# The attention offset mu: from the bias operand of the tanh to a product on TensorE

**Profiler page.** The page is one execution under the profiler, slowest core; times in us unless marked ns, Lnnn a source line. Parts: engine busy times, 40 slices in busy tenths (PEclk is TensorE's granted clock), DMA queues, the critical chain, the costliest instruction groups (busy, mean ns, idle before and its releaser), DMA issues.

```text
span 4549.8 us, 57558 instructions; the slowest of 8 cores (4535.4 to 4549.8 us)
## 1 busy us (share of the span) xinstructions
PE 3437.4 (76%) x14770; PEld 1189.8 (26%) x14770; DVE 3359.5 (74%) x4001; ACT 4092.8 (90%) x4275; POOL 216.3 (5%) x360
## 2 busy tenths in 40 slices
PE   5878777877888777877766777777777777787774
PEld 4543222422243222322222212111221122111112
DVE  5657777777777777677755887788788887777666
ACT  3459999899989999899986999999999999999980
POOL 1210000000010000000001000000000000000000
PEclk9778999799897998777687868976988688655557
DMA  7753333233332333333347111121112111211100
GB/s 222 230 182 117 93 103 101 88 112 104 100 122 75 94 103 102 113 109 107 110 133 136 62 45 44 43 82 43 45 45 81 42 45 42 73 45 45 45 30 23
DMA packets 235787, 402.30 MB, mean 88 GB/s; under 512 B 30162, under 2 KB 198098, under 8 KB 225748
## 3 DMA queue, kind: packets, MB, share of 16 engines
q1 hardware_dynamic: 210388, 318.90, 23.9%
q0 software_dynamic: 25088, 79.71, 5.8%
HBM read 335.58 MB, written 71.30 MB: 89 GB/s over the span
## 4 chain that ended last, share of the span: by engine, by line
ACT 65%; issue 17%; PE 9%; DVE 7%; DMA 1%; ACTq 1%; DVEq 0%; SPq 0%; POOL 0%; POOLq 0%
ACT tb L102 53%; ACT eb L102 10%; PE bg L93 3%; PE pj L93 3%; DVE wb L120 3%; PE op L93 1%; DVE stat L425 1%; PE sc L94 1%; ACTq L52 1%; PE trp L98 1%; PE sc L93 1%; ACT th L102 1%; DVE rt L116 0%; ACT xn L102 0%; DMA vxb<-vd 0%
## 5 line engine op out<-in xcount | busy, mean ns | idle before, releaser
L102 ACT ACTIVATE tb<-sc,mub 128x1024 bf16<-128x1024 f32 x2048 | 3334.4, 1670 | 124.8 <-PE sc L94 92.3
L102 ACT ACTIVATE eb<-sc 128x1024 bf16<-128x1024 f32 x2048 | 3203.9, 1584 | 0.0
L120 DVE SCALAR_TENSOR_TENSOR wb<-tb,eb 128x1024 bf16<-128x1024 bf16 x2048 | 2501.4, 1223 | 876.6 <-ACT eb L102 796.7
L94 PE MATMUL sc<-qt,kb 64*128 64x512 bf16 x4096 | 973.9, 462 | 882.8 <-ACT eb L102 878.2
L93 PE MATMUL op<-wb,vb 128*128 128x512 bf16 x4096 | 1582.1, 476 | 22.2 <-DVE s1b L106 20.3
L94 PEld LDWEIGHTS sc<-qt,kb 64*128 64x128 bf16 x4096 | 256.0, 96 | 1931.5 <-issue 1930.6
L93 PEld LDWEIGHTS op<-wb,vb 128*128 128x128 bf16 x4096 | 249.1, 103 | 652.2 <-issue 652.2
L93 PE MATMUL bg<-xnt,b_wk 128*128 128x512 bf16 x768 | 211.7, 386 | 0.0
L93 PE MATMUL bg<-b_wv,xnt 128*128 128x256 bf16 x1536 | 211.6, 276 | 0.0
L93 PEld LDWEIGHTS bg<-b_wv,xnt 128*128 128x128 bf16 x1536 | 152.4, 99 | 73.8 <-issue 6.5
L102 ACT ACTIVATE xn<-xb,rn,rs 128x1024 bf16<-128x1024 f32 x64 | 78.8, 1233 | 92.3 <-DVE rn L120 92.3
(11 more groups left out here) (158 smaller groups left out, 1904.1 us busy)
## 6 DMA issues: line engine op xcount, KB each, us to landing
vb<-vd SPq DMA_DIRECT2D x512, 192.0 KB, 2.4
kb<-ktd SPq DMA_DIRECT2D x512, 128.0 KB, 2.4
xnt<-xnd SPq DMA_DIRECT2D x48, 1024.0 KB, 5.9
xb<-xkv SPq DMA_DIRECT2D x64, 512.0 KB, 8.1
vd<-vev POOLq DMA_DIRECT2D x128, 192.0 KB, 3.8
vxb<-vd SPq DMA_DIRECT2D x128, 192.0 KB, 2.5
xnd<-xnt POOLq DMA_DIRECT2D x16, 1024.0 KB, 8.7
ktd<-kev POOLq DMA_DIRECT2D x128, 128.0 KB, 2.2
```

Of the source, the lines that this page charges most:

```text
L94: return lambda e: e.matmul(out, lhsT, rhs, start=start, stop=stop, tile_position=tp)
L102: return lambda e: e.activation(out, in_, func, **kw)
L120: return lambda e: e.scalar_tensor_tensor(out, a, s, b, op0=op0, op1=op1)
```

**Timings so far.**

| what | value |
|---|---|
| time, median of 3 runs (lowest to highest) | 4562.34 us (4553.93 to 4562.97) |
| the profiled execution's own time | 4551.35 us |
| its span, slowest core | 4549.8 us (cores 4535.4 to 4549.8) |
| mean granted TensorE clock, cores | 0.792 to 0.802 of full speed |
| PE busy | 3437.4 us, 76% of the span |
| PEld busy | 1189.8 us, 26% |
| DVE busy | 3359.5 us, 74% |
| ACT busy | 4092.8 us, 90% |

**Task.**

```python
def attention(x, Wq, bq, Wk, bk, Wv, bv, Wo, bo, mu):   # 16 heads of 64; x is 2 x 8192 x 1024
    q, k, v = split_heads(x @ Wq.T + bq), split_heads(x @ Wk.T + bk), split_heads(x @ Wv.T + bv)
    scores = einsum('bhqd,bhkd->bhqk', q, k) / 8
    scores = sigmoid(scores - mu) * exp(scores)
    scores = scores / sum(scores, axis=-1)
    return merge_heads(einsum('bhqk,bhkd->bhqd', scores, v)) @ Wo.T + bo

x = layernorm(x + attention(layernorm(x) * gamma + beta, ...))
x = layernorm(x + ffn(x, ...))      # token shift, r = sigmoid(..), k = relu(..)**2, r * (k @ Wv.T)
```

**Patch.** The 128x1024 tanh loses its bias operand `mub`. At the start VectorE builds `mu3`, whose rows 0 to 2 and 64 to 66 hold three BF16 parts of -8 mu, spread over 512 columns, and `onem`, all ones. In every slot TensorE first writes onem (3 rows) x mu3 (3 rows x 512) into each half of the score bank, and the scores are accumulated onto that. The factor that the exp gets from it is the same for all keys. The bias stays in the small tanh of the preceding row (`weights_x`).

```diff
+        mu3 = sb(big, "mu3", [128, 512], BF16)
+        onem = sb(big, "onem", [128, 128], BF16)
+        mc = [sb(big, f"mc{i}", [128, 1]) for i in range(3)]
+        mcb = sb(big, "mcb", [128, 1], BF16)
...
+        DVE.wait(tok_id)
+        DVE.run(lambda e: e.memset(onem[:], 1.0))
+        DVE.step(ts(mc[0][:], mu_sb[:], -8.0, None, AX.mult))
+        for i in range(3):
+            DVE.step(cp(mcb[:], mc[0][:]))
+            DVE.step(cp(mc[1][:], mcb[:]))
+            DVE.step(tt(mc[0][:], mc[0][:], mc[1][:], AX.subtract))
+            for r in (i, 64 + i):
+                if r == 0:
+                    DVE.step(tt(mc[2][:], mc[1][:], idf[:, r:r + 1], AX.mult))
+                else:
+                    DVE.step(stt(mc[2][:], mc[1][:], idf[:, r:r + 1], mc[2][:], AX.mult, AX.add))
+        tok_mu3 = DVE.step(cp(mu3[:], mc[2][:].to_broadcast([128, 512])))
...
             if n >= 2:
                 PE.wait((a2, n - 1))
+            PE.wait(tok_mu3)
+            for h in range(2):
+                r = slice(64 * h, 64 * h + 3)
+                PE.run(mm(sc[n % 2][:, 512 * h:512 * (h + 1)], onem[r, :], mu3[r, :],
+                          True, False, (64 * h, 0)))
             for h in range(2):
                 r = slice(64 * h, 64 * h + 64)
                 f = mm(sc[n % 2][:, 512 * h:512 * (h + 1)], kb[G % 4][r, 128 * j:128 * (j + 1)],
-                       qt[u % 2][r, :], True, True, (64 * h, 0))
+                       qt[u % 2][r, :], False, True, (64 * h, 0))
...
-            ACT.run(act(tb[n % 4][:], sc[n % 2][:], AF.Tanh, bias=mub[:], scale=0.0625))
+            ACT.run(act(tb[n % 4][:], sc[n % 2][:], AF.Tanh, scale=0.0625))
             ACT.sig(act(eb[n % 4][:], sc[n % 2][:], AF.Exp, scale=0.125), a2)
```

**Predicted.** The prediction took ScalarE's tanh and exp to set the pace in the attention slots. From 4562 us it took 190 off and added 40, 20 and 5, giving about 4437 us, range 4350 to 4555.

**After the run.** The kernel now needs 3.4% more time.

The changed kernel takes 4718.66 us (4699.77 to 4812.85, 4 runs) against 4558.47 us in the same session: a ratio of 1.0338, 95% interval 1.0304 to 1.0372. It is slower by some 160 us. In some executions, such as the one of 4812.85 us and two of the three with the products moved, the cores of one die run at a lower clock than usual and take longer, and the ratios compare only the others. The profiled execution took 4699.77 us, with a span of 4698.0 us on its slowest core.

A forecast was written before the change was run, and what follows sets the result against it.

The forecast's parts named there:

- gain of 190 us from the tanh: In the 2048 attention slots, dropping the tanh's bias operand saves 0.09 to 0.10 us each, 185 to 205 us off.
- 40 us for slots with projections: In some 830 slots with projections, TensorE comes near or over ScalarE's new pace, losing half of the gain.
- 20 us for slots at the lower clock: Added to the forecast time for attention slots where TensorE runs at the lower clock.
- 5 us for the start: At the kernel's start, about 25 small added VectorE steps cost perhaps 5 us.
- The overlap: In each slot, the two three-row products on TensorE were taken to overlap as the two score products do.
- the price: Per slot on TensorE, the two added products cost some 0.2 us at the full clock, some 0.4 at the lower.
- The way in which the prediction saw the time end slower: Products do not overlap; TensorE limits about 1,300 background-work slots, 0.25 us longer each: about 4820 us; chance of slower 0.14.
- roughly 0.8 us of slack: enough for 0.4: At the lower clock, the tanh waits in ScalarE for almost an exp after the scores, leaving room for the products.

**Why the prediction was wrong.**

The prediction was 4437 us, faster; measured were 4719 us, slower. Its sum was a gain of 190 us from the tanh, less 40 us for slots with projections, 20 us for slots at the lower clock and 5 us for the start.

- The gain was right. A tanh without the bias operand costs 0.92 us, where it cost 1.01. With the products left out and only the bias taken away the kernel took 4379.5 us against 4554.8, 175 us less, where 190 were forecast. The Trainium skill ("ScalarE: Activation LUTs", What ACT_TABLE_LOAD costs) states that each pointer operand, such as a bias column, adds about 93 ns to an activation; the trace agrees with 0.09 us.
- The overlap was right, the price too low. Two three-row products take 0.39 us at the full clock and 0.60 at the lower, as two score products do. But they were to add 0.2 us to TensorE's slot at the full clock and 0.4 at the lower, and they add 0.32 and 0.54: the scores begin some 0.10 us later behind them than they do behind products of 64 rows (0.22 us). The way in which the prediction saw the time end slower, products that do not overlap, is not what happened; that it would be TensorE that then sets the pace was right.
- The step that failed is "roughly 0.8 us of slack: enough for 0.4", which let the products at the lower clock cost next to nothing, and with it the 20 us for slots at the lower clock. That step compared the products with the wait between the exp's end and the next tanh. It never added up TensorE's own slot at that clock. Before, scores and values took some 1.5 us of 1.92 (317 us busy of 400 in the last stretch). The products add 0.54, which makes 2.05, over ScalarE's new 1.82 and over the old 1.92. The timeline row that the step read shows how little room there was: TensorE stood idle 0.34 us before the scores, and ScalarE's slot was to shrink by 0.10, so that not even the 0.4 fitted. With the products moved behind the value products, off that way from exp to tanh, a slot without background work still took 2.06 us. It was TensorE's time, not the latency.
- The second thing it missed is the clock. The prediction priced the products at either clock, but said nothing of what they would do to the clock itself. In the stretch around 1900 to 2300 us it fell from 0.73 to 0.57 and a slot went from 1.92 to 2.23 us; slots 768 to 1023, by the starts of their tanh, ran from 1869 to 2381 us before and from 1883 to 2474 after, 79 us longer. Without the products they took 490 us, at a clock of 0.80. That the clock falls with the products is shown; by what rule is not.
- The 40 us for projections were half of what it cost. Between 1500 and 1800 us, where the clock stayed at 0.92, half of the gain was indeed left: 161 slots fit where 158 had. But the whole of slots 0 to 767 took 1565 us, where it had taken 1545 and without the products took 1485: 80 us, more than the gain.
- By stretches, on the slowest core of one execution each, the products cost this much (from the starts of the tanh):

| slots, background work | before, us | without the products | the change | cost of the products | the change with 64 rows in place of 3 |
|---|---|---|---|---|---|
| 0 to 767, mostly projections | 1545 | 1485 | 1565 | 80 | 1478 |
| 768 to 1023, the preceding row | 512 | 490 | 591 | 102 | 488 |
| 1024 to 1791, mostly output projection and FFN | 1542 | 1484 | 1563 | 79 | 1478 |
| 1792 to 2047, none | 489 | 468 | 524 | 56 | 468 |

- The start cost nothing that shows: the added VectorE steps, 18 and not about 25, ran from 7.9 to 12.8 us, and the first tanh of the slots began at 318 us, before at 325.

The main cause of the measured outcome: the products cost 339 us (4719 with them, 4380 without), because where TensorE is granted the lower clock they make it the limit, and because the three-row products kept it busy without bringing it to the higher clock. Both are shown in the slots without background work, and with 64 rows the cost is gone in every stretch of the table. With 64 rows instead of 3 in the same products, with the same columns, the clock in the slots without background work was 1.00 instead of 0.50, and the kernel took 4359 us, 4.4% less than before. With three more matmuls of 128 rows in each of the last 192 slots the clock rose to 1.00 in most of them and a slot there fell from 2.05 to 1.82 us; the last of them on the slowest core ran at 0.81 and took 2.1. With 32 rows the kernel took 4494 us, with the gap of 0.10 us between products and scores as large as with 3. With 33 rows, which closed that gap, it took 4383 us, and the clock rose once more: the gap, with what it does to the clock, is the smaller, second part of the cost.

The Trainium skill ("TensorE: Matmul & The Clock Gate", What's actually happening) says that the clock follows how busy TensorE has been recently. By that the change should have raised it, and the time would have been near the 4359 to 4380 us of the runs in which the products cost nothing or were left out. This case does not bear that out if busy is read as the share of time: the clock was 0.50 at 99.6% busy (398.61 us of 400) with three rows, and 1.00 at 63% (250.07 of 400) with 64. Part of that lower share is the faster clock itself; but without the products, too, the clock was higher, 0.63, at a lower share, 76% (304.59 of 400).

**What to carry to other kernels.**

When work moves from one engine to another, add up the receiving engine's whole slot at the clock that the trace grants it there, stretch by stretch; slack on one wait says nothing of the sum. In this kernel a product on 3 rows took as long as one on 64, and the clock with it was lower than without it (0.50 against 0.63 in the slots without background work): when small constants go through TensorE, try the same columns on as many rows as the products next to them use, padded with zeros. A busy share near 100% beside a granted clock of half is a row to look for before adding anything.

**What the runs showed of the hardware that was not expected.**

- The granted clock rose with the rows of a product, though its columns stayed the same and the added rows were zero on one side: 3, 32, 33 and 64 rows gave 0.50, 0.63, 0.86 and 1.00 in the slots without background work, and no product at all gave 0.63. From 32 to 33 rows the gap before the scores went as well, so that step is not the rows' alone.
- Useless matmuls made the kernel faster: three more per slot in the last 192 slots, and on the slowest core these took 369 us in place of 392 (one run).
- A change between products on up to 32 rows and on 64 rows costs about 0.10 us: the scores follow the products after 0.32 us with 3 rows and after 0.22 with 64, at the full clock. The Trainium skill ("TensorEngine Tiling (Array Packing)", Tiling Modes) says that changing the tiling mode drains TensorE. The 0.10 us fit that; no row here shows the drain itself.
